# Layer norm, ternary weights and a top-k hidden layer: the first five steps of a software pipeline in another order on ScalarE, on GpSimd and in the load queue

**Profiler page.** The page is one execution under the profiler, slowest core; times in us unless marked ns, Lnnn a source line. Parts: engine busy times, 40 slices in busy tenths (PEclk is TensorE's granted clock), DMA queues, the critical chain, the costliest instruction groups (busy, mean ns, idle before and its releaser), DMA issues.

```text
span 632.3 us, 8712 instructions
## 1 busy us (share of the span) xinstructions
PE 586.0 (93%) x2482; PEld 266.3 (42%) x2482; DVE 539.4 (85%) x657; ACT 544.0 (86%) x724; POOL 376.3 (60%) x712
## 2 busy tenths in 40 slices
PE   8799669999999999999999999999999999997573
PEld 7434324444444444444444444444444444443221
DVE  5796998998998899888888888898998888899882
ACT  1797659999999999999999999999999999989942
POOL 0126386777776547585565457545857555757773
PEclk9999789999999999999999999999999999999887
DMA  8982234545465454555454554545564454434462
GB/s 331 320 263 51 50 83 85 116 91 129 100 109 126 66 118 87 113 101 133 95 124 100 103 117 73 123 78 125 102 133 90 95 101 100 79 74 83 91 95 80
DMA packets 184581, 71.66 MB, mean 113 GB/s; under 512 B 168144, under 2 KB 176336, under 8 KB 183888
## 3 DMA queue, kind: packets, MB, share of 16 engines
q1 hardware_dynamic: 184528, 71.07, 51.2%
HBM read 20.72 MB, written 8.39 MB: 46 GB/s over the span
## 4 chain that ended last, share of the span: by engine, by line
PE 71%; DVE 8%; issue 6%; POOL 6%; ACT 3%; DMA 1%; DVEq 0%; POOLq 0%; ACTq 0%
PE z_ps L972 27%; PE o_ps L992 15%; PE u_ps L955 14%; PE o_ps L985 14%; ACT junk L542 2%; DVE w_sb L772 1%; DVE w_sb L815 1%; DVE z_sb L801 1%; POOL tmp L423 1%; DVE m L777 1%; POOL nmean L374 1%; POOL b L388 1%; ACT hh L579 1%; DVE hT L751 1%; POOL rs L384 1%
## 5 line engine op out<-in xcount | busy, mean ns | idle before, releaser
L542 ACT ACTIVATE junk<-z_sb,t_col 128x2048 f16<-128x2048 f32 x128 | 255.1, 1995 | 10.8 <-POOL t_col L442 9.8
L972 PE MATMUL z_ps<-t_syn,xhT 128*128 128x512 f16 x1024 | 231.0, 379 | 2.7 <-DVE t_syn L663 2.7
L972 PEld LDWEIGHTS z_ps<-t_syn,xhT 128*128 128x128 f16 x1024 | 99.8, 98 | 134.3 <-issue 18.1
L985 PE MATMUL o_ps<-t_out,hT 128*128 128x512 f16 x512 | 122.4, 395 | 16.8 <-DMA hT<-hh 12.4
L955 PE MATMUL u_ps<-weff,xT_sb 128*128 128x512 f32 x256 | 117.5, 602 | 2.3 <-ACT x1s L561 2.3
L992 PE MATMUL o_ps<-t_out,hT 128*128 128x512 f16 x512 | 116.1, 380 | 0.0
L423 POOL TENSOR_SCALAR tmp<-signs,dev 128x1 f32<-128x1 f32 x64 | 40.3, 629 | 124.3 <-ACT junk L542 123.4
L801 DVE SCALAR_TENSOR_TENSOR z_sb<-z_ps,sc,bias_z 128x1024 f32<-128x1024 f32 x64 | 82.0, 1280 | 18.4 <-PE z_ps L972 18.2
L772 DVE SCALAR_TENSOR_TENSOR w_sb<-z_sb,t_col 128x2048 f32<-128x2048 f32 x32 | 86.6, 2707 | 6.4 <-POOL t_col L442 6.2
L542 ACT ACTIVATE junk<-z_sb,start 128x2048 f16<-128x2048 f32 x32 | 64.0, 2001 | 29.7 <-DVE z_sb L801 29.7
L985 PEld LDWEIGHTS o_ps<-t_out,hT 128*128 128x128 f16 x512 | 51.5, 101 | 83.1 <-issue 16.0
(11 more groups left out here) (118 smaller groups left out, 605.4 us busy)
## 6 DMA issues: line engine op xcount, KB each, us to landing
xT_sb<-in_xT SPq DMA_DIRECT2D x16, 512.0 KB, 4.0
out_y<-y_sb SPq DMA_DIRECT2D x32, 256.0 KB, 2.9
z_sb<-in_w_synT SPq DMA_DIRECT2D x4, 1024.0 KB, 12.3
hh<-in_w_outT SPq DMA_DIRECT2D x2, 1024.0 KB, 9.6
z_sb<-in_w_outT SPq DMA_DIRECT2D x2, 1024.0 KB, 10.5
hT<-hh SPq DMA_TRANSPOSE x66, 4.3
weff<-in_wT SPq DMA_DIRECT2D x2, 512.0 KB, 4.7
w_sb<-in_dwT SPq DMA_DIRECT2D x2, 512.0 KB, 5.6
```

The costliest lines, as they stand in the source:

```text
L542: a_.activation(junk[:, n % 2, :], z_sb[:, t % ZS, :], ACT.Sign, bias=at, scale=-1.0, accum_out=signs[:, j, r:r + 1]).then_inc(counted, 1)
L972: last = mm(z_ps[:, c, b * BANK:(b + 1) * BANK], xhT[:, j, h * KD + k, :], t_syn[:, k, n0:n0 + BANK], start=k == 0 and h == 0, stop=k == K ...
L985: mm(o_ps[t % OS][:, :], hT[:, j, 0, c, :], t_out[:, c, :], start=c == 0, stop=False)
```

**Timings so far.**

- time, median of 3 runs: 633.76 us (633.39 to 636.13)
- the profiled execution: 634.05 us, span 632.3 us
- TensorE (PE) busy: 586.0 us, 93%
- VectorE (DVE) busy: 539.4 us, 85%
- ScalarE (ACT) busy: 544.0 us, 86%
- GpSimd (POOL) busy: 376.3 us, 60%
- PE busy between 250 and 550 us: 300.00 us of 300

**Reference program.**

```python
x = _layernorm(x + x @ (W + delta_W).T)               # 4096 tokens, D = 512
# then, with the layer's ternary weights:
z = x_flat @ ternary_quant(W_syn).T + b_syn           # N = 2048
k = max(1, int(N * (1.0 - TARGET_SPARSITY)))          # 204
topv, _ = jax.lax.top_k(z, k)
thresh = topv[:, -1:]
hidden = jnp.where(z >= thresh, jax.nn.relu(z), 0.0)
out = hidden @ ternary_quant(W_out).T + b_out
x = _layernorm(x + layernorm(x + out, gamma, beta))
# ternary_quant(W) = clip(round(W / mean|W|), -1, 1) * mean|W|
```

**Patch.** ScalarE, GpSimd and the load queue get other orders in the steps 0 to 4, written out call by call; `COUNTS` is the order of all counts, from which `count_no` takes the semaphore values. From step 5 on the order of every engine is as before. TensorE's and VectorE's lists are also written out, with the same order as before. Two waits move with the calls they guard (for vecs_made into `add_bout`, for t_out_made into `mm3_hi`).

```diff
         def count_no(t, r):
-            s = t + (r == ROUNDS - 1)
...
-            return whole + order.index(r) + 1
+            return COUNTS.index((t, r)) + 1
...
             transpose_x(0)
-            sp.dma_start(bias_z[:, :], ...).then_inc(bsyn_loaded, 16)
             load(1)
             load_out(0)
+            sp.dma_start(bias_z[:, :], ...).then_inc(bsyn_loaded, 16)
+            for k, src in enumerate((b_out, gamma, beta)):
+                sp.dma_start(vecs[:, k, :], ...).then_inc(vec_loaded, 16)
             load_out(1)
             load_out(2)
             transpose_x(1)
             load_out(3)
-            for k, src in enumerate((b_out, gamma, beta)):
-                sp.dma_start(vecs[:, k, :], ...).then_inc(vec_loaded, 16)
+            transpose_x(2)
             load(2)
-            for s in range(1, LAST + 2):
-                if s % 2 and (s + 5) // 2 < PAIRS:
-                    load((s + 5) // 2)
-                if live(s + A_X):
-                    transpose_x(s + A_X)
-                if live(s - L_SEL):
-                    transpose_hi(s - L_SEL)
-                    transpose_lo(s - L_SEL)
...
+            transpose_x(3)
+            transpose_lo(0)
+            load(3)
+            transpose_hi(0)
+            transpose_x(4)
+            transpose_hi(1)
+            transpose_lo(1)
+            transpose_x(5)
+            load(4)
+            transpose_lo(2)
+            transpose_hi(2)
...
 (ScalarE)
             ln1_out(-2, 1)
-            hi_x(1)
             sign_syn(3)
             sign_syn(4)
+            hi_x(1)
+            sign_syn(5)
             sum_nnz()
-            for i in range(5, 8):
-                sign_syn(i)
+            sign_syn(6)
             sum_out(0)
+            sign_syn(7)
             square1(-1, 2)
             sum_out(1)
             count(0, 0)
+            ln1_out(-1, 2)
             first_step(0)
-            ln1_out(-1, 2)
...
+            count(1, 0)
+            first_step(1)
+            count(1, 1)
+            square1(1, 4)
+            second_step(1)
+            count(1, 2)
+            count(0, 4)
+            ln1_out(1, 4)
+            hi_h(0)
+            count(1, 3)
+            count(2, 0)
+            hi_x(4)
+            square1(2, 5)
+            count(1, 4)
+            first_step(2)
+            count(2, 1)
...
+            hi_h(1)
+            hi_x(5)
+            count(2, 3)
+            count(3, 0)
+            count(2, 4)
+            first_step(3)
+            square2(3, 0)
+            square1(3, 6)
...
 (GpSimd)
+            update(2, 3)
+            mean_r(0)
+            add_bout(1)
+            add_beta(0)
+            scales(3)
+            second_base(3)
+            update(3, 2)
+            add_beta(1)
+            update(3, 3)
+            mean_v(0)
+            second_base(4)
+            add_bout(2)
+            scales(4)
+            mean_r(1)
+            update(4, 2)
```

More of the change, by code:

```diff
@@ L51 @@
 L_SEL, L_MM3, L_LN2, L_OUT = 2, 3, 4, 4
-A_X, A_LN1, A_MM1 = 1, 3, 3
+A_X, A_HI, A_LN1, A_MM1 = 1, 3, 3, 3
 LAST = TILES - 1 + L_OUT
@@ L56, with first_of @@
 TAIL = 4
+FILLED, DRAIN = 5, 28
+COUNTS = [
+    (0, 0), (0, 1), (0, 2), (0, 3), (1, 0), (1, 1), (1, 2), (0, 4), (1, 3), (2, 0), (1, 4), (2, 1), (2, 2),
+    (2, 3), (3, 0), (2, 4), (3, 1), (3, 2), (3, 3), (4, 0), (3, 4), (4, 1), (4, 2), (4, 3),
+]
+for s in range(FILLED, DRAIN):
+    COUNTS += [(s, 0), (s - 1, 4), (s, 1), (s, 2), (s, 3)]
+COUNTS += [
+    (28, 0), (27, 4), (28, 1), (28, 2), (28, 3), (29, 0), (28, 4), (29, 1), (29, 2), (29, 3), (30, 0),
+    (29, 4), (30, 1), (30, 2), (30, 3), (31, 0), (30, 4), (31, 1), (31, 2), (31, 3), (31, 4),
+]
+def first_of(s):
+    return s + A_LN1
 def live(t):
@@ L307, in _ @@
             transpose_x(0)
-            sp.dma_start(bias_z[:, :], b_syn.rearrange("(a n) -> a n", a=1).broadcast_to([P, N]))\
-                .then_inc(bsyn_loaded, 16)
             load(1)
             load_out(0)
+            sp.dma_start(bias_z[:, :], b_syn.rearrange("(a n) -> a n", a=1).broadcast_to([P, N])).then_inc(bsyn_loaded, 16)
+            for k, src in enumerate((b_out, gamma, beta)):
+                sp.dma_start(vecs[:, k, :], src.rearrange("(a n) -> a n", a=1).broadcast_to([P, D])).then_inc(vec_loaded, 16)
             load_out(1)
@@ L315, in _ @@
             load_out(3)
-            for k, src in enumerate((b_out, gamma, beta)):
-                sp.dma_start(vecs[:, k, :], src.rearrange("(a n) -> a n", a=1).broadcast_to([P, D])).then_inc(vec_loaded, 16)
+            transpose_x(2)
             load(2)
-            for s in range(1, LAST + 2):
+            transpose_x(3)
[9 more added lines that the diff above has]
+            transpose_hi(2)
+            for s in range(FILLED, DRAIN):
                 if s % 2 and (s + 5) // 2 < PAIRS:
                     load((s + 5) // 2)
-                if live(s + A_X):
-                    transpose_x(s + A_X)
-                if live(s - L_SEL):
-                    transpose_hi(s - L_SEL)
-                    transpose_lo(s - L_SEL)
-                if live(s - 1 - L_OUT):
-                    store(s - 1 - L_OUT)
+                transpose_x(s + A_X)
+                transpose_hi(s - L_SEL)
+                transpose_lo(s - L_SEL)
+                store(s - 1 - L_OUT)
+            transpose_x(29)
+            transpose_hi(26)
+            transpose_lo(26)
+            store(23)
+            transpose_x(30)
+            transpose_hi(27)
+            transpose_lo(27)
+            store(24)
+            transpose_x(31)
+            transpose_hi(28)
+            transpose_lo(28)
+            store(25)
+            transpose_hi(29)
+            transpose_lo(29)
+            store(26)
+            transpose_hi(30)
+            transpose_lo(30)
+            store(27)
+            transpose_hi(31)
+            transpose_lo(31)
+            store(28)
+            store(29)
+            store(30)
+            store(31)
             for j in range(2):
@@ L390, in add_bout @@
             def add_bout(t):
+                if t == 0:
+                    pool.wait_ge(vecs_made, 1)
                 pool.wait_ge(x1_ready, t + 1)
@@ L450, in _ @@
             scales(-1)
[L451 to L469, removed]
+            second_base(0)
@@ new lines, in _ @@
+            scales(0)
+            update(0, 2)
+            update(0, 3)
+            second_base(1)
+            scales(1)
+            update(1, 2)
+            update(1, 3)
+            second_base(2)
+            add_bout(0)
+            scales(2)
+            update(2, 2)
+            update(2, 3)
[7 more added lines that the diff above has]
+            update(3, 3)
@@ new lines, in _ @@
+            mean_v(0)
[4 more added lines that the diff above has]
+            update(4, 2)
+            update(4, 3)
+            mean_v(1)
+            add_beta(2)
+            for s in range(FILLED, DRAIN):
+                second_base(s)
+                mean_r(s - L_MM3)
+                add_bout(s - L_MM3 + 1)
+                scales(s)
+                update(s, 2)
+                update(s, 3)
+                mean_v(s - L_MM3)
+                add_beta(s - L_MM3 + 1)
@@ new lines, in _ @@
+            second_base(28)
+            mean_r(25)
+            add_bout(26)
+            scales(28)
+            update(28, 2)
+            update(28, 3)
+            mean_v(25)
+            add_beta(26)
+            second_base(29)
+            mean_r(26)
+            add_bout(27)
+            scales(29)
+            update(29, 2)
+            update(29, 3)
+            mean_v(26)
+            add_beta(27)
+            second_base(30)
+            mean_r(27)
+            add_bout(28)
+            scales(30)
@@ new lines, in _ @@
+            update(30, 2)
+            update(30, 3)
+            mean_v(27)
+            add_beta(28)
+            second_base(31)
+            mean_r(28)
+            add_bout(29)
+            scales(31)
+            update(31, 2)
+            update(31, 3)
+            mean_v(28)
+            add_beta(29)
+            mean_r(29)
+            add_bout(30)
+            scales(32)
+            mean_v(29)
+            add_beta(30)
+            mean_r(30)
+            add_bout(31)
+            scales(33)
@@ L471, in _ @@
+            mean_v(30)
+            add_beta(31)
+            mean_r(31)
+            scales(34)
+            mean_v(31)
+            scales(35)
         @block.scalar
@@ new lines, in _ @@
+            first_step(1)
[13 more added lines that the diff above has]
+            count(2, 1)
+            second_step(2)
+            count(2, 2)
+            ln1_out(2, 5)
+            hi_h(1)
+            hi_x(5)
@@ new lines, in _ @@
+            count(2, 3)
[4 more added lines that the diff above has]
+            square1(3, 6)
+            count(3, 1)
+            second_step(3)
+            count(3, 2)
+            ln1_out(3, 6)
+            hi_h(2)
+            square3(4, 0)
+            count(3, 3)
+            hi_x(6)
+            count(4, 0)
```

(268 more changed lines are left out.)

**Estimate beforehand.** The prediction took TensorE to set the time wherever it has work. It summed 633.76 + 3.2 (tile 0's high halves) + 0.4 (later VectorE chain) = 637.4 us, and forecast 637.3 us, between 634.2 and 641.0 us.

**Outcome.** New time over old: 1.0097, so slower.

| | before | after |
|---|---|---|
| median | 633.43 us (5 runs, 633.17 to 636.13) | 640.00 us (5 runs, 639.08 to 640.54) |
| ratio | | 1.0097, 95% interval 1.0086 to 1.0109 |
| profiled execution, span | 634.05, 632.3 us | 640.48, 638.7 us |
| TensorE busy | 586.0 us | 587.5 us |
| VectorE busy | 539.4 us | 537.4 us |

A forecast was written before the change was run, and what follows sets the result against it.

The forecast's parts named there:

- TensorE bounds the kernel and what it loses early stays lost: TensorE, busy for all 300 us between 250 and 550 us, never regains what it loses in the first 100 us.
- The high halves of tile 0 become the last wait: First product with t_out: high halves land at 89.5 to 90.5 us, TensorE waits 4 to 5 us longer, net loss 3.2.
- The wait of 1.45 us before the sum over tile 1's ok: TensorE's idle 1.45 us at 92.06 us for ok(1) closes, cutting about 4.7 us to a net loss of 3.2.
- The same swap for tile 2 should just fit: Load queue, tile 2: low halves ahead of high halves should just fit; the sum has no time for it.
- VectorE's chain up to the low halves of tile 0 comes 0.4 us later: At the start: sum_nnz 0.7 us later, ln1_out ahead of first_step gives some 0.3 back; about 0.4 us more up to lo_h(0).
- The input load load(2) behind a transpose delays mm1 of tile 4 by some 3 us, inside idle time: load(2) behind transpose_x(2) delays mm1(4) by some 3 us, inside the 6 us TensorE idles before 68 us.
- The rival in which GpSimd escapes VectorE, so that the low halves of tile 0 are ready 2 us sooner,: ScalarE's earlier counts free GpSimd once, lo_h(0) some 2 us sooner, high halves within 3 us of issue: 634.0 us; no separate chance.

**Why the prediction was right in direction and short in size.**

The main cause of the 6.6 us is the load queue, which transposes the low halves of h ahead of the high halves for tiles 0 and 2, where the third product (mm3) takes the high halves first. Put into the kernel before with nothing else changed, the two swapped pairs, with the input load between tile 0's as in the change, made it 1.0093 times as long (1.0077 to 1.0108); the whole change made it 1.0097 (1.0086 to 1.0109) times as long. With both pairs put back in the changed kernel, the load behind tile 0's, the ratio was 1.0015 (1.0005 to 1.0025).

The prediction was 637.3 us, range 634.2 to 641.0, slower the likeliest; measured were 640.0. Its sum was 3.2 us for tile 0's pair, 0.4 us for the later start and nothing for tile 2's pair. In runs made from the kernel before, tile 0's pair alone cost 4.8 us by the medians, and tile 2's pair on top of it another 1.4 us; 1.3 us were left for all the other new orders together. These are medians of separate comparisons, and they add up to 7.5 us, not to 6.6. Both pairs were dearer than the sum had them: tile 0's in size, tile 2's as a term put at nothing.

**TensorE bounds the kernel and what it loses early stays lost: right.** From the first product (mm1) of tile 8 on, behind the last disturbed product, the rest of the span took between 499.6 and 501.5 us in all eight kernels: before, after, and the six made from them.

**The high halves of tile 0 become the last wait: right, and undersized.** I had the product 7.8 to 8.8 us behind the issue of the low halves. It was 8.93 us in the changed kernel (83.04 to 91.97) and 9.02 and 8.97 us in the two kernels made from the one before that had this edit of the queue. With the input load of the fourth pair of tiles, load(3), moved behind both transposes it was 6.92 us, so the load between them is 2.0 us of it: its 512 KB, and about 1 us in which the DMA rate fell to between 45 and 67 GB/s as the queue went from transpose to load. The page "DMA: Bandwidth & Descriptors" of the Trainium skill, section "Queues, rings and completion order", says that each DMA engine takes a queue's descriptors in ring order; the traces agree, as the load landed 5.0 us after its issue at 84.97 us and the transpose issued behind it, at 86.11 us, landed after 5.7. The wait of 1.45 us before the sum over tile 1's ok did close as I had it. In the traces of the kernel before and of the same kernel with tile 0's pair swapped alone, the sum behind the product moved from 92.06 to 95.70 us, by 3.6 us, and 0.6 us of that came back where TensorE had waited for ok of tile 3: 3.0 us are left at mm1 of tile 8, where I had 3.2. But that trace is of the fastest of its runs, and by the medians the pair cost 4.8 us (by the interval of the ratio, 3.1 to 5.8). In the changed kernel's own trace the product of tile 0 also took 6.47 us in place of 5.31, at a granted clock of 0.51 between 90 and 98 us; the sum had no term for that.

**"The same swap for tile 2 should just fit": wrong, and this is the step that failed.** Alone in the kernel before it cost a ratio of 1.0052 (1.0038 to 1.0065), 637.64 against 633.91 us. The trace before already spoke against it: low halves issued at 115.74 us, 1.9 us in the queue, and the median of 4.3 us from issue to landing put the high halves at 121.9 us, and at 122.4 with the 4.8 us that they took in the changed kernel, while TensorE wanted the product at 120.00. It could have fitted only if TensorE came later by tile 0's delay and VectorE did not. But VectorE is not independent of TensorE in that stretch. It reads a flag which TensorE sums behind the high halves' product, so in the changed kernel it waited 2.69 us behind tile 0's (98.59 us) and 2.89 us behind tile 1's (116.06 us). VectorE's pass that makes the low halves of tile 2, whose end releases their transpose, slid along: they were issued at 121.52 us in the changed kernel, at 116.58 with tile 0's order put back, at 115.74 before. The wait of 1.94 us came on top of tile 0's delay.

**The sum had no term for the clock.** Where TensorE had idled 2.48 or 3.13 us before tile 2's product, the product took 5.30 us; where it had idled 1.94 us it took 3.61. The granted clock was 0.83 on average between 120 and 130 us in both cases of the first kind, with 1.2 GHz for a part of it, and 1.00 in the second. That fits the pairs not adding: alone they cost 4.8 and 3.7 us by the medians, together 6.2, as the second wait is shorter and at full clock behind the first. It also fits that putting back tile 0's pair alone in the changed kernel brought 1.1 us and putting back tile 2's as well another 4.6. The length of the wait alone does not say which clock follows. The page "TensorE: Matmul & The Clock Gate" of the Trainium skill, "Part 1: The HAM clock gate", gives the two levels and says that the point at which they change varies from run to run; the traces agree, as 2.40 us of idle time near the end were followed by a product of 5.30 us in one trace and of 3.61 us in another. With both pairs put back even 3.13 us, before 614.24 us, were followed by a product of 3.61.

**VectorE's chain up to the low halves of tile 0 comes 0.4 us later: right in size, for another reason.** I had put it down to sum_nnz, ScalarE's sum behind which TensorE adds up nsyn. TensorE's sum came at 32.53 us, 0.1 us later than before and 0.3 us later counted from the product in front of it, not 0.7. In three of the four traces with the new start TensorE waited 1.1 to 1.6 us for the transposed x of tile 1 in place of that; this transpose held the queue for 4.7 to 5.3 us in all four, behind the reordered loads, in place of 1.2 to 1.4. The low halves of tile 0 were issued 0.2 to 0.6 us later in these three, which had the full clock in this stretch. In the profiled execution of the change it was 1.4 us, and mm1 of tile 2 ran at the low clock there (5.38 us in place of 3.68); the three others had the same orders without that, so the orders alone do not bring it.

**The input load load(2) behind a transpose delays mm1 of tile 4 by some 3 us, inside idle time: right.** mm1 of tile 4 waited 2.97 us for this input load, and that lay inside idle time: the wait for ok of tile 0, which had ended at 68 us before, went from 6.10 to 1.26 us.

**The rival in which GpSimd escapes VectorE, so that the low halves of tile 0 are ready 2 us sooner,** did not come: the GpSimd operation of 2.27 us before the first mask took 2.28 us after, and these halves were issued later in every trace with the new orders.

What stays open: the 1.3 us (ratio 1.0015) that are left with both pairs put back were not parted further, and the sum of shifts at single instructions does not give the medians to better than 1 to 2 us, as the low clock falls on other instructions from one execution to the next.

**What to carry to other kernels.**

In a queue that works in order, put the transfer whose data is ready first and used first in front; a transfer placed behind one that waits inherits its wait, even when its own data has lain ready for microseconds. Where an order is changed at several places, work out each place from its own rows and do not take one delay as slack for the next: an engine that reads a flag or a sum of the delayed engine slides along with it. A wait on TensorE can cost more than its length: behind waits of 2.48 and 3.13 us the next product took 1.7 us longer, behind one of 11.11 us 2.9 us longer than its 3.6 at full clock; behind others of 2.9 to 3.2 us it took no longer.

**What the runs showed of the hardware that was not expected.**

- A plain load between two transposes cost 2.0 us of delay to the second, and at the change from transpose to load the DMA rate fell to between 45 and 67 GB/s for about 1 us, from 210 and up to 380; between two transposes it did not fall below 153.
- The same idle time of TensorE was followed by either clock. 1.93 and 1.94 us left the next product at 3.61 us in three traces, and 2.48 us gave 5.30; but 2.40 us gave 5.30 in one trace and 3.61 in another, and 3.13 us gave 5.30 in the stretch around 123 us of one trace and 3.61 around 614 us of another.
- The same transpose of x, issued while the loads of t_out's weights ran, held the queue for 1.23 to 1.37 us in the four traces with the old order of the loads and for 4.72 to 5.25 us in the four with the new.
